# Embedding, layer norms, first expert layer and Fourier-attention inputs run batch by batch beside the Fourier core

## The diff under test

Only batch 0 goes through convolution, layer norm, projection and splitting before the core. The loop over units runs on to 144, and each engine calls a `side` function in it: while the core works on batch b - 1, the sides bring batch b up to its pieces in DRAM, and take batch t = b - 2 through output projection, residual, layer norm, gate, expert and residual. `UB` is 16 units, one batch. Both normalisations of these layers are scaled by GpSimd with a power of -0.5 and applied by ScalarE; biases are added on TensorE by a matmul with a row of ones. The argument's multiple of pi is rounded on ScalarE in two activations. The four subtractions that leave the remainders for the next pieces are on VectorE (`first_left`, `third_piece`). Attention with the values is done for both token halves in one call, in odd units. Side work uses PSUM bank 7 (`SIDE`) and bank 6 between heads (`ATTEND`). Buffers that shared memory with one another get their own.

```diff
+            def store_piece(b, s, p):
+                heads = slice(b * H, (b + 1) * H)
+                sp.wait_ge(piece_made[s][p], b + 1)
+                sp.dma_start(q_dram[s, p, heads].rearrange("g (d t) -> (g d) t", d=DH),
+                             piece[s][p][:, 0, :]).then_inc(piece_out[s][p], 16)
+                sp.dma_start(k_dram[s, p, heads].rearrange("g (d t) -> (g d) t", d=DH),
+                             piece[s][p][:, 1, :]).then_inc(piece_out[s][p], 16)
...
+            def load_expert(b):
+                j = b % 2
...
+            sp.wait_ge(op_mask, 16 * 4 * NOP)
+            sp.wait_ge(op_one, NOP)
+            for b in range(B):
+                for s, p in ((1, 0), (0, 0), (1, 1), (1, 2), (0, 1), (0, 2)):
+                    store_piece(b, s, p)
+                for s, p in ((1, 0), (0, 0), (1, 1), (1, 2), (0, 1), (0, 2)):
+                    sp.wait_ge(piece_out[s][p], 32 * b + 32)
+                for g in range(H):
+                    load_operands(b * H + g)
+                    if g == 1 and b >= 2:
+                        load_expert(b - 2)
+                if b + NX < B:
+                    load_x(b + NX)
+            load_expert(B - 2)
+            load_expert(B - 1)
             sp.wait_ge(e_sum, 1)
...
+            def side(u):
+                b, step = u // UB + 1, u % UB
+                t = b - 2
+                if 0 < b < B:
+                    if step == 2:
+                        layer_scale("in", b)
+                if t >= 0:
+                    if step == 9:
+                        layer_scale("ffn", t)
             def fold(dst, src, n):
...
+            side(1)
             for i in range(NHEAD):
                 quotient(i)
+                side(2 * i + 3)
             ratios(NHEAD - 1)
+            for u in range(NUNIT + 2, UB * (B + 1)):
+                side(u)
         @block.scalar
...
+            def keep_turned(k, b):
+                act.wait_ge(nrm_turned[k], b + 1)
+                if k == "ffn":
+                    nc.scalar.activation(nrm_t[k][:, :], bank[SIDE][:, 0:L], ACT.Identity,
+                                         accum_out=tok_sum[:, b:b + 1]).then_inc(nrm_t_made[k], 1)
+                else:
+                    nc.scalar.copy(nrm_t[k][:, :], bank[ATTEND if k == "o" else SIDE][:, 0:L]).then_inc(nrm_t_made[k], 1)
...
+            def gate_exp(b):
+                act.wait_ge(neg_made, b + 1)
+                nc.scalar.activation(ex0[:, :], lg0[:, :], ACT.Exp, bias=sm0[:, 0:1], accum_out=sm0[:, 1:2]).then_inc(ex_made, 1)
+            def side(u):
+                b, step = u // UB + 1, u % UB
+                t = b - 2
+                if 0 < b < B:
+                    if step == 0:
+                        keep_h(b)
+                    if step == 3:
+                        normalise("in", b)
+                    if step == 4:
+                        keep_turned("in", b)
+                    if step == 5:
+                        keep_args(b)
+                    if step == 6:
+                        keep_values(b)
+                        half_turns(b)
+                        first_piece(b, 1)
+                    if step == 7:
+                        whole_turns(b)
+                    if step == 8:
+                        second_piece(b, 1)
+                        first_piece(b, 0)
+                    if step == 10:
+                        second_piece(b, 0)
+                if t >= 0:
+                    if step == 6:
+                        keep_turned("o", t)
+                    if step == 10:
+                        normalise("ffn", t)
+                    if step == 11:
+                        keep_turned("ffn", t)
+                    if step == 13:
+                        gate_exp(t)
+            act.wait_ge(v_set, 1)
+            keep_h(0)
+            normalise("in", 0)
+            keep_turned("in", 0)
+            keep_args(0)
+            first_piece(0, 1)
+            half_turns(0)
+            whole_turns(0)
+            keep_values(0)
+            second_piece(0, 1)
+            first_piece(0, 0)
+            second_piece(0, 0)
             def first_den(u):
                 act.wait_ge(filled["d0"], u + 1)
@@ -504,16 +623,16 @@
...
+            for u in range(-1, UB * (B + 1)):
                 this, nxt = 0 <= u < NUNIT, u + 1 < NUNIT
                 if nxt:
...
+            def reduce_args(b):
+                dve.wait_ge(whole, b + 1)
+                wait(dve, left_made[0], b)
+                nc.vector.scalar_tensor_tensor(arg[0][:, :, :], turns[:, :, :], -PI, arg[1][:, :, :],
+                                               ALU.mult, ALU.add).then_inc(arg_step, 1)
+            def clip_args(b):
+                dve.wait_ge(arg_step, b + 1)
+                nc.vector.tensor_scalar(arg[0][:, :, :], arg[0][:, :, :], HALF_PI, -HALF_PI, ALU.min, ALU.max).then_inc(arg_made[0], 1)
+            def first_left(b, s):
+                dve.wait_ge(piece_made[s][0], b + 1)
+                nc.vector.tensor_tensor(left[s][:, :, :], arg[s][:, :, :], piece[s][0][:, :, :], ALU.subtract).then_inc(left_made[s], 1)
+            def third_piece(b, s):
+                dve.wait_ge(piece_made[s][1], b + 1)
+                wait(dve, piece_out[s][2], 32 * b)
+                nc.vector.tensor_tensor(piece[s][2][:, :, :], left[s][:, :, :], piece[s][1][:, :, :],
+                                        ALU.subtract).then_inc(piece_made[s][2], 1)
...
+            def add_attention(b):
+                hb = h[:, 2 * b:2 * b + 2, :]
+                dve.wait_ge(proj_done, b + 1)
+                nc.vector.tensor_tensor(hb, two(bank[SIDE][:, 0:L]), hb, ALU.add).then_inc(attn_added, 1)
...
+            def last_stats(n):
+                dve.wait_ge(ffn_added, n // 2 + 1)
...
+            def side(u, place):
+                b, step = u // UB + 1, u % UB
+                t = b - 2
+                at = (step, place)
+                if 0 < b < B:
+                    if at in ((1, 1), (1, 2)):
+                        moments("in", b, place - 1, h_made)
+                    if at in ((1, 3), (1, 4)):
+                        aggregate("in", b, place - 3)
+                    if at == (7, 2):
+                        first_left(b, 1)
+                    if at == (9, 3):
+                        third_piece(b, 1)
+                    if at == (9, 4):
+                        first_left(b, 0)
+                    if at == (11, 2):
+                        third_piece(b, 0)
+                    if at == (8, 1):
+                        reduce_args(b)
+                    if at == (8, 2):
+                        clip_args(b)
+                if t >= 0:
+                    if step == 4:
+                        divide_o(t, place - 1)
+                    if at == (7, 4):
+                        add_attention(t)
+                    if at in ((8, 3), (8, 4)):
+                        moments("ffn", t, place - 3, attn_added)
+                    if at in ((9, 1), (9, 2)):
+                        aggregate("ffn", t, place - 1)
+                    if at == (12, 4):
+                        gate_logits(t)
+                    if at == (13, 1):
+                        gate_top(t)
+                    if at == (13, 2):
+                        gate_index(t)
+                    if at == (14, 1):
+                        gate_value(t)
+                    if at == (15, 3):
+                        gate_column(t)
+                    if at == (15, 4):
+                        add_expert(t)
+                if t >= 1 and at in ((0, 1), (0, 2)):
+                    last_stats(2 * t - 2 + place - 1)
+            for u in range(2):
+                moments("in", 0, u, h_made)
+            for u in range(2):
+                aggregate("in", 0, u)
+            first_left(0, 1)
+            reduce_args(0)
+            clip_args(0)
+            third_piece(0, 1)
+            first_left(0, 0)
+            third_piece(0, 0)
+            dve.wait_ge(s_late, nW[2])
             def times_num(u, c, before, scale=1.0):
...
+            for u in range(-1, UB * (B + 1)):
                 this, nxt = 0 <= u < NUNIT, u + 1 < NUNIT
                 if this:
                     times_den(u, "dB", taken["dA"])
-                if u >= 3:
+                if 3 <= u < NUNIT + 3:
                     divide_one(u - 3)
+                if u >= 0:
+                    side(u, 1)
                 if nxt:
                     times_den(u + 1, "dA", act_done["d0"])
...
+            def convolve(b):
+                j = b % NX
+                pe.wait_ge(x_in[j], 32 * (b // NX) + 32)
+                wait(pe, ffn_added, b - 2)
+                for u in range(2):
+                    o = bank[SIDE][:, u * C:(u + 1) * C]
+                    for t in range(5):
+                        rows = P if t < 4 else CIN
+                        nc.tensor.matmul(o, xs[j][0:rows, u * P + 2 * t:u * P + 2 * t + P], conv_w_sb[0:rows, t, :],
```

(212 more changed lines are left out.)

445 lines of the change are left out of this document (152 added, 293 removed).

## The computation

```
h = conv1d(x, 9 taps) + bias            # 8 batches, 64 -> 128 channels, 256 tokens
h = h + fourier_attention(layernorm(h))
h = h + one_of_16_experts(layernorm(h)) # one expert per batch: argmax of a gate on the token mean
h = h + softmax_attention(layernorm(h)) # residual inside on the normalised input; 8 heads of 64
h = h + top2_of_8_experts(layernorm(h))

# fourier_attention, per batch and head (8 heads of 16 dimensions)
diff  = q[:, None, :] - k[None, :, :]
score = prod(sin(R * diff) / diff, axis=-1)      # over the 16 dimensions
a4    = score ** 4
out   = (a4 / (sum(a4) + 1e-6)) @ v              # then w_proj, b_proj
```

## Where the time went without the edit

| | before |
|---|---|
| median of three runs | 1655.04 us (1654.44 to 1657.05) |
| profiled execution / its span | 1655.15 / 1653.4 us |
| TensorE matmul busy | 1127.7 us (68%) |
| VectorE busy | 1278.3 us (77%) |
| ScalarE busy | 978.0 us (59%) |
| GpSimd busy | 989.8 us (60%) |

### Profiler output for the unedited kernel

One profiled execution on the slowest core, in us unless ns is written; L12 is line 12 of the kernel. 1 busy time (PEld: TensorE's weight loads), 2 busy tenths in 40 slices (PEclk: granted clock), 3 DMA queues, 4 the chain that ended last, 5 costly groups with the idle time before them and its releaser, 6 DMA issues.

```text
span 1653.4 us, 18668 instructions
## 1 busy us (share of the span) xinstructions
PE 1127.7 (68%) x5016; PEld 553.6 (33%) x5016; DVE 1278.3 (77%) x1731; ACT 978.0 (59%) x1348; POOL 989.8 (60%) x597
## 2 busy tenths in 40 slices
PE   6505666666666666666666666664549999996998
PEld 5401222222222222222222222221336666674776
DVE  1479999999999999999999999997544555554332
ACT  0357777777777777777777777775222333432332
POOL 1046999999999999999999999999000000000000
PEclk9855555555555555555555555555557999996999
DMA  5040000000000000000000000000000000000000
GB/s 135 28 131 11 8 5 8 6 7 7 6 8 6 8 7 6 8 5 8 6 6 8 6 8 6 7 3 0 0 26 1 1 1 0 0 1 0 1 0 26
DMA packets 29311, 21.24 MB, mean 13 GB/s; under 512 B 5552, under 2 KB 25872, under 8 KB 29232
## 3 DMA queue, kind: packets, MB, share of 16 engines
q1 hardware_dynamic: 23264, 16.76, 3.7%
q10 hardware_dynamic: 5968, 3.58, 0.8%
HBM read 12.99 MB, written 7.34 MB: 12 GB/s over the span
## 4 chain that ended last, share of the span: by engine, by line
PE 32%; POOL 25%; DVE 24%; issue 13%; ACT 3%; DMA 1%; SPq 1%; DVEq 0%; POOLq 0%; ACTq 0%; PEldq 0%
DVE rest L705 10%; DVE qk L712 8%; POOL qk L379 5%; PE pair L1178 5%; POOL qk L409 5%; POOL qk L402 4%; PE pair L1306 4%; PE pair L1297 3%; PE pair L1196 3%; PE pair L1185 3%; PE pair L1067 3%; POOL den_f L379 2%; POOL ratio L386 2%; POOL num_f L379 2%; POOL num_x L413 2%
## 5 line engine op out<-in xcount | busy, mean ns | idle before, releaser
L1067 PE MATMUL pair<-q_op,k_op 10*128 10x512 bf16 x2048 | 532.0, 603 | 422.5 <-DVE rest L705 201.0
L712 DVE SCALAR_TENSOR_TENSOR qk<-pair,qk 128x1024 f32<-128x1024 f32 x384 | 457.4, 1205 | 46.9 <-PE pair L1067 46.9
L492 ACT ACTIVATE pair<-pair 128x1024 f32<-128x1024 f32 x384 | 373.6, 1007 | 165.4 <-PE pair L1067 162.1
L705 DVE SCALAR_TENSOR_TENSOR rest<-pair,rest 128x1024 f32<-128x1024 f32 x384 | 445.2, 1215 | 2.4 <-ACT pair L492 2.4
L1067 PEld LDWEIGHTS pair<-q_op,k_op 10*128 10x128 bf16 x2048 | 94.1, 99 | 802.8 <-DVE rest L705 322.2
L379 POOL TENSOR_TENSOR qk<-rest 128x1024 f32<-128x1024 f32 x64 | 150.7, 2355 | 38.9 <-DVE rest L705 38.8
L379 POOL TENSOR_TENSOR qk<-qk 128x1024 f32<-128x1024 f32 x64 | 150.3, 2349 | 25.1 <-DVE qk L712 25.1
L409 POOL TENSOR_TENSOR qk<-qk 128x1024 f32<-128x1024 f32 x64 | 150.9, 2357 | 0.0
L402 POOL TENSOR_TENSOR qk<-qk 128x1024 f32<-128x1024 f32 x64 | 150.4, 2350 | 0.0
L1077 PE MATMUL pair<-v_ext,weight 128*128 128x17 f32 x512 | 132.2, 380 | 17.1 <-ACT weight L508 17.1
L1077 PEld LDWEIGHTS pair<-v_ext,weight 128*128 128x128 f32 x512 | 118.5, 322 | 71.6 <-issue 53.7
(11 more groups left out here) (167 smaller groups left out, 1483.4 us busy)
## 6 DMA issues: line engine op xcount, KB each, us to landing
k_op<-k_pieces SPq DMA_DIRECT2D x256, 12.0 KB
q_op<-q_pieces SPq DMA_DIRECT2D x256, 12.0 KB
q_pieces<-piece SPq DMA_DIRECT2D x12, 256.0 KB, 2.3
k_pieces<-piece SPq DMA_DIRECT2D x12, 256.0 KB, 2.8
xs<-in_x SPq DMA_DIRECT2D x16, 64.0 KB, 4.1
w_sb<-in_w ACTq DMA_DIRECT2D x1, 1024.0 KB
out<-h SPq DMA_DIRECT2D x1, 1024.0 KB, 5.1
q_op<-in_q_rows SPq DMA_DIRECT2D x16, 40.0 KB
```

The lines of the kernel that those rows point to most:

```text
L492: nc.scalar.activation(a[:, :], a[:, :], ACT.Sin).then_inc(act_done[c], 1)
L705: nc.vector.scalar_tensor_tensor(n, pair[PAIR[c]][:, :], scale, n, ALU.mult, ALU.mult).then_inc(taken[c], 1)
L712: nc.vector.scalar_tensor_tensor(d, pair[PAIR[c]][:, :], 1.0, d, ALU.mult, ALU.mult).then_inc(taken[c], 1)
L1067: mm = nc.tensor.matmul(a[:, t * 512:(t + 1) * 512], k_op[j][r:r + ROWS, lane, par * P:(par + 1) * P], q_op[j][r:r + ROWS, :, lane, :], st ...
```

## Timing with the edit

The kernel now needs 7.0% more time.

The changed kernel takes 1768.26 us (1765.71 to 1769.96, four runs) where the kernel before takes 1654.74 us beside it: a ratio of 1.0697, 95% interval 1.0651 to 1.0744. It is slower, as forecast, but by about 114 us instead of 17, and outside the range.

A forecast was written before the change was run, and what follows sets the result against it. VectorE was taken to bound the Fourier core, GpSimd close behind. 1655 - 115 (removed outside the core) + 74 (VectorE's extra work) + 58 (bursts and ScalarE extras) = 1672 us, range 1620 to 1722.

The forecast's parts named there:

- What the change removes outside the core: Before and behind the Fourier core: serial work of one batch goes away, 115 us saved together.
- 76 in front: Ahead of the Fourier core: it starts near 43 us instead of near 119 us, 76 us earlier.
- 39 behind: Between last attention matmul and next layer's first transposes: 66 us shrink to about 27 us, 39 us saved.
- VectorE's extra work: Inside the core: subtractions, reduction, clip, bn_stats and small operations add 10.5 us a batch, 74 us in all.
- the price of bursts on the other engines: Inside the core: TensorE's bursts and ScalarE's extras, with Exp table switches, cost some 8 us a batch net, 58 us.
- The rival: In the core: bursts hide in TensorE's idle 170 of 460 us, only VectorE's 74 us remain; 1614 us, faster, chance 0.33.

## Review

### Why the prediction was wrong

The main cause of the loss: the Fourier core became 228 us longer, because work of TensorE, ScalarE and GpSimd for other batches was put into their in-order queues ahead of fills for which VectorE then waits. VectorE's gaps in the core grew from 43 to 189 us (worked out from the starts and ends of its instructions), its own side operations came to 76 us. With the side matmuls of TensorE alone on 16-bit operands, and so in shorter bursts, the core was 78.7 us shorter. With all side work left out of the loop, the core fell from 1251.5 to 1035.5 us, against 1023.4 before the change.

- **What the change removes outside the core: right in sum.** Forecast were 115 us, 76 in front and 39 behind; measured were 67.5 in front and 44.2 behind, 112 us: two errors that partly cancel. The 4.6 us in the layers behind are not the change's: that stretch took between 411.4 and 422.6 us in the other kernels, which leave those layers as they are (last section). The front fell short because ScalarE's queue first issues the loads of the later weights. In the chain of waits of the changed kernel (start, duration, what) its first step for batch 0, a table load and the copy of the convolution's result, comes at 24.49 us:

```profile
10.52 10.82 ACTq L453
21.38 1.77 ACTq L453
...
24.49 1.28 ACT L488
25.79 0.38 ACT h L488
```

- **VectorE's extra work: right.** Forecast 10.5 us a batch and 74 us in all, measured 10.7 and 75.6 us. There is luck in it: the four subtractions were forecast at 0.93 us each, and three took 0.68 us, one 2.00 us because it began during a fold of GpSimd. That every part of it adds in full is only partly borne out: with the four subtractions shortened so that VectorE had 1.8 us a batch less, the batch became 1.1 us shorter.

- **The step that failed: the price of bursts on the other engines.** The prediction put the waits that TensorE's bursts and ScalarE's extras cause at 8 us a batch net, 58 us in all. They were 20.4 us a batch (gaps of 25.2 us against 4.8), 147 us in all. The mechanism was named correctly, the term was mis-sized. For the convolution the size could be read: 5.53 us for one batch before the change, 5.6 us in the core plus 1 us of bias rows, of which VectorE waited 4.7. But the convolution is only 6.6 us of the 18 or so that TensorE's side work takes in a batch; the expert, the output projection and the q and k projections come in units that also hold the paired attention. In the unit with the output projection VectorE waited 4.4 us, in that with the expert 3.4, and 1.7 and 1.9 us of these went when the operands were cut to 16 bits. The prediction's 8 us are called "net" and are added up from no row. What stood ready could not cover more: a burst of 6.6 us left a gap of 4.7, so it covered about 2 us. GpSimd's side work, which also holds VectorE up, stands in no term of the sum.

- **How the 228 us divide.** With the side matmuls on operands of 16 bits the core was 78.7 us shorter: that is the part of TensorE's bursts beyond their short form. Without the Exp of the gate, and so without two table loads of 1.28 us a batch, it was 18.3 us shorter, though ScalarE was busy for only 68% of the core (662.14 of 980 us). The pairing of the attention matmuls and the new buffers are left with 12 us. With three cuts at once (16-bit side matmuls, no Exp, short subtractions) the core was 107.3 us shorter and the kernel still no faster than before: 1657.22 us, ratio 1.005 (1.0021 to 1.008). What remains between that core of 1144.2 us and the one without side work, 109 us, is 62 us of VectorE's other operations, some 43 us of gaps and 4 us by which its products took longer. Of the 43 us, 12 stand ahead of VectorE's reciprocal and end with GpSimd; in the core before there were none. In the changed kernel eight small steps of a layer norm run on GpSimd ahead of the folds whose result the reciprocal needs:

```profile
550.21 0.20 POOL L375 TENSOR_TENSOR lnw_in<-agg_in,eps_col 128x2 f32<-128x2 f32 x1
...
552.53 0.22 POOL L388 TENSOR_SCALAR lnw_in<-lnw_in 128x2 f32<-128x2 f32 x1
552.71 2.37 POOL L427 TENSOR_TENSOR eight<-eight 128x1024 f32<-128x1024 f32 x1
...
557.26 0.95 DVE L918 RECIPROCAL rec_pair<-den_pair 128x128 f32<-128x128 f32 x1 [1.88 <-POOL den_pair L432]
```

That these steps cause the wait is read from the order; no run took them out. The other 31 us were not divided; ScalarE's other steps and what is left of the bursts are the candidates.

- **The rival, that the bursts hide in TensorE's idle time: refuted.** The rival left only VectorE's 74 us in the core; shorter bursts alone gave 78.7 us back. TensorE was idle for 170 of 460 us in the core before, and it still is for 387 of 980 us after. Much of it is waiting for a pair to come free: of the 509.5 us for which TensorE is idle ahead of its fills, 237.1 end with a numerator product of VectorE. Such a wait does not make the next fill early.

- **VectorE or GpSimd for the subtractions: not what decides.** With them on GpSimd the kernel took 1775.69 us, ratio 1.0782 (1.0739 to 1.0824), no better. GpSimd's fold came later, ScalarE's reciprocal estimate waited 5.45 us for it, the copy behind it in ScalarE's order was late, and VectorE waited 4.59 us for the fill that needed the freed pair.

### What to carry to other kernels

Work that is pipelined into a loop is free only where an engine is ahead; an engine that is idle because it waits for buffers is not ahead. Price each insertion by its length less the stock of finished buffers at that place, on every engine in the ring, and sum over the places (here the convolution shows it: 6.6 us long, about 2 us of stock, 4.7 us lost); average idle time did not tell. Here a shorter burst (16-bit operands) paid more than the choice of engine for the elementwise work; whether the same matmuls cut into pieces and spread over many units would do as well was not tried, nor whether TensorE can be kept at its higher clock in the core.

### What the runs showed of the hardware

- A subtraction of 64 elements a partition took 1.58 us on VectorE when it began while a fold of GpSimd was reading from SBUF, and 0.22 us in other places; it ended 0.08 us after that fold. The whole subtraction took 2.00 us in that place of the changed kernel and 0.68 us elsewhere. The Trainium skill, SBUF — State Buffer, section "SBUF: two separate sides", says that a VectorE operation with two SBUF inputs and a GpSimd operation that reads SBUF exclude each other for a whole instruction; this trace agrees.
- The row of the changed kernel gives TensorE's granted clock as 1.00 in the core, but its trace holds no clock event before 1351.6 us, and a stretch without an event reads 1.00. Durations show the level. In the kernel before, whose first event is at 28.7 us, the convolution of one batch took 5.52 us ahead of that event and 3.07 us behind it, at a recorded 1.00 (the level of 2.4 GHz):

```profile
13.40 5.52 PE L1016 MATMUL pair<-conv_w_sb,xs 128*128 128x128 f32 x20 [13.40 <-DMA xs<-in_x]
...
30.02 3.07 PE L1016 MATMUL pair<-conv_w_sb,xs 128*128 128x128 f32 x20 [0.29 <-PE pair L1016]
```

In the core of the changed kernel the same taps take 5.6 us, as at the lower level, and its fills take 604 ns, against 603 ns in the core before at a recorded 0.50 (1.2 GHz). So the level was the lower one in both cores, and a convolution in the core cost nearly twice what it costs at the higher one. The Trainium skill, TensorE: Matmul & The Clock Gate, section "Seeing it yourself", warns that clock-gate events in traces have been seen to be unreliable. Here the recorded events fit the durations, and it is the stretch without an event that misleads.

- The layers behind the core took as long as TensorE was slow in them: 411.4, 418.8 and 422.6 us in traces that record 36.7, 55.1 and 60.7 us of this stretch at 0.50 (the kernels with short subtractions, with the change, and with 16-bit side matmuls), though these layers are the same in all three.
- Five convolution taps of 32-bit operands came as ten matmul instructions and took 2.80 us, the same taps at 16 bits as five instructions and 0.82 us, in cores whose fills took 604 ns in both.
